# Attention pooling on eight cores: weights and folds shared out anew, the exponential between two ReLUs

### What is the reference?

```python
# query (2048, 128), keys (2048, 200, 128), mask (2048, 200), all weights float32
q = jnp.broadcast_to(query[:, None, :], keys.shape)
att_input = jnp.concatenate([q, keys, q - keys, q * keys], axis=-1)      # 512 wide
h1 = jax.nn.relu(jnp.einsum('bsk,kh->bsh', att_input, W1) + b1)          # 64 wide
h2 = jax.nn.relu(jnp.einsum('bsh,hg->bsg', h1, W2) + b2)                 # 64 wide
scores = (jnp.einsum('bsg,go->bso', h2, W3) + b3)[..., 0]
scores = jnp.where(mask == 0, -1e9, scores)
weights = jax.nn.softmax(scores, axis=-1)
output = jnp.einsum('bs,bsd->bd', weights, keys)                         # (2048, 128)
```

### What does the change do?

VectorE makes the weights of 112 rows, two blocks fewer. The other 144 rows are made by columns, 41 on GpSimd and 23 on ScalarE: seven before ScalarE's first bias, the others in steps 0 to 9, between the first and the second ReLUs. Chunks 1 to 3 get a fold each, so that there are 13. The rest of the mask comes in two loads, of chunks 3 to 7 ahead of the keys of chunk 5, and of chunks 8 to 15 ahead of those of chunk 8; before, it was one load ahead of chunk 6. The exponential runs after the first half of the second ReLU and not ahead of both.

```diff
--- before.py
+++ after.py
@@ -28,7 +28,9 @@
 
 SC = S + 1
 RING = 7
-MASK_AFTER, MASK_FIRST = 5, 3
+MASK_AFTER = 5
+MASK_LOADS = [(0, 3), (3, 8), (8, 16)]
+MASK_AT = {1: 5, 2: 8}
 PIECES = [(0, 0, 4), (0, 4, 8), (0, 8, 12), (0, 12, 16), (1, 0, 8), (1, 8, 16), (2, 0, 8), (2, 8, 16)]
 
 
@@ -49,11 +51,13 @@
 PARAMS = IS2_AT + 1
 
 WE_SINGLE, WE_BLOCK = 16, 8
-WE_ROWS = 128
+WE_ROWS = 112
 WE_BLOCKS = (WE_ROWS - WE_SINGLE) // WE_BLOCK
 WE_START, W3_AFTER = 8, 3
 
-SLICES = (34, 42, 50, 57, 64)
+POOL_H = 41
+ACT_H = {-1: (41, 48), 0: (48, 50), 1: (50, 52), 2: (52, 54), 3: (54, 57), 5: (57, 60), 7: (60, 62), 9: (62, 64)}
+SLICES = (28, 35, 41)
 
 BURST = 2
 BANKS = 4
@@ -112,7 +116,7 @@
 
 
 
-FOLDED = [8 * n for n in range(4, 14)]
+FOLDED = [8 * n for n in range(1, 14)]
 FOLD, FOLD_LATER = S // 4, 6
 
 
@@ -217,7 +221,7 @@
 
         early_loaded = sem("early_loaded")
         params_loaded = sem("params_loaded")
-        mask_loaded = [sem("first_mask_loaded"), sem("rest_mask_loaded")]
+        mask_loaded = [sem(f"mask_loaded{part}") for part in range(len(MASK_LOADS))]
         first_keys = [sem(f"first_keys{i}") for i in range(len(PIECES))]
         keys_loaded = [sem(f"keys_loaded{i}") for i in range(RING)]
         w1_ready = sem("w1_ready")
@@ -235,6 +239,7 @@
         we_rows = sem("we_rows")
         block_product = sem("block_product")
         we_slice = sem("we_slice")
+        act_slice = sem("act_slice")
         l1_done = sem("l1_done")
         relu1_done = sem("relu1_done")
         l2_done = sem("l2_done")
@@ -264,7 +269,8 @@
         @block.sync
         def _(sp):
 
-            def load_mask(part, n0, n1):
+            def load_mask(part):
+                n0, n1 = MASK_LOADS[part]
                 for q in range(QUADS):
                     sp.dma_start(mask_sb[32 * q:32 * q + R4 * PARTS, n0:n1, :],
                                  mask[q * R4 * PARTS:(q + 1) * R4 * PARTS, n0:n1, :]).then_inc(mask_loaded[part], 16)
@@ -274,10 +280,11 @@
                 sp.dma_start(ring[:, n, i0 * S:i1 * S], keys[n][:, i0 * S:i1 * S]).then_inc(first_keys[i], 16)
                 if i == MASK_AFTER:
                     sp.wait_ge(mask_cleared, 1)
-                    load_mask(0, 0, MASK_FIRST)
+                    load_mask(0)
             for n in range(PIECES[-1][0] + 1, NCH):
-                if n == RING - 1:
-                    load_mask(1, MASK_FIRST, NCH)
+                for part, at in MASK_AT.items():
+                    if n == at:
+                        load_mask(part)
                 if n >= RING:
 
                     sp.wait_ge(rows_summed, summed_through(8 * (n - RING + 1) - 1))
@@ -329,7 +336,7 @@
                 for h in range(h0, h1):
                     ins = nc.gpsimd.tensor_scalar(we[:, WE_ROWS:, h], q_t[:, WE_ROWS:], w4[:, h:h + 1], w_key[:, h:h + 1],
                                                   ALU.mult, ALU.add)
-                if h1 == H:
+                if h1 == POOL_H:
                     ins.then_inc(we_slice, 1)
 
             def split_parts(n):
@@ -388,7 +395,7 @@
             done = 0
             for n in range(NCH):
 
-                upto = SLICES[n] if n < len(SLICES) else H
+                upto = SLICES[n] if n < len(SLICES) else POOL_H
                 if done < upto:
                     weights(done, upto)
                 done = upto
@@ -408,6 +415,15 @@
             act.dma_start(par[:, EARLY:], params[:, EARLY:]).then_inc(params_loaded, 16)
 
 
+            def columns(h0, h1):
+                for h in range(h0, h1):
+                    ins = nc.scalar.activation(we[:, WE_ROWS:, h], q_t[:, WE_ROWS:], ACT.Identity,
+                                               scale=w4[:, h:h + 1], bias=w_key[:, h:h + 1])
+                if h1 == H:
+                    ins.then_inc(act_slice, 1)
+
+            act.wait_ge(w1_ready, 2)
+            columns(*ACT_H[-1])
             act.wait_ge(params_loaded, 16)
             act.wait_ge(qw_done, 1)
             nc.scalar.activation(bias1[:, :], ps_2[0][:, 0:B // 2], ACT.Identity,
@@ -484,12 +500,14 @@
                     fold_copy(k)
                 for k in helped_at(t, 0):
                     help_copy(k)
-                for n in range(NCH):
-                    if t == l3_step(n):
-                        exps(n)
-                if 1 <= t <= NSTEP:
-                    for half in range(2):
+                if t in ACT_H:
+                    columns(*ACT_H[t])
+                for half in range(2):
+                    if 1 <= t <= NSTEP:
                         relu2(t - 1, half)
+                    for n in range(NCH):
+                        if half == 0 and t == l3_step(n):
+                            exps(n)
 
                 for k in helped_at(t - 1, 1):
                     help_sum(k)
@@ -524,6 +542,7 @@
                     pe.wait_ge(we_rows, weights_made(k))
                 elif 4 * k == WE_ROWS:
                     pe.wait_ge(we_slice, 1)
+                    pe.wait_ge(act_slice, 1)
                 if k >= 2:
 
                     pe.wait_ge(relu1_done, k - 1)
@@ -665,7 +684,7 @@
             for b in range(W3_AFTER, WE_START):
                 block_of_weights(b)
 
-            later = {6: [8], 7: [9, 10], 8: [11], 9: [12, 13]}
+            later = {6: [8], 7: [9], 8: [10], 9: [11]}
 
             def softmax(n, op):
 
@@ -674,8 +693,9 @@
                 if op == 0:
                     dve.wait_ge(l3_done, n + 1)
                     dve.wait_ge(filled, n + 1)
-                    if n in (0, MASK_FIRST):
-                        dve.wait_ge(mask_loaded[n > 0], 16 * QUADS)
+                    for part, (n0, _) in enumerate(MASK_LOADS):
+                        if n == n0:
+                            dve.wait_ge(mask_loaded[part], 16 * QUADS)
                     nc.vector.copy_predicated(sc[:, b, :], mask_sb[:, n, :],
                                               ps_b[BANK["scores", n][0]][:, 0:S]).then_inc(masked, 1)
                 elif op == 1:
```

### What does the profiler show before the change?

The page is one execution under the profiler, slowest core; times in us unless marked ns, Lnnn a source line. Parts: engine busy times, 40 slices in busy tenths (PEclk is TensorE's granted clock), DMA queues, the critical chain, the costliest instruction groups (busy, mean ns, idle before and its releaser), DMA issues.

```text
span 137.7 us, 5639 instructions; the slowest of 8 cores (132.5 to 137.7 us)
## 1 busy us (share of the span) xinstructions
PE 113.8 (83%) x1547; PEld 65.0 (47%) x1547; DVE 121.3 (88%) x567; ACT 96.3 (70%) x256; POOL 98.6 (72%) x204
## 2 busy tenths in 40 slices
PE   4669786849989899998999969999999999865050
PEld 1145443426545565654556546666555556432010
DVE  1599999999998989896988958898999999999984
ACT  0144782927777776897887849898988989864282
POOL 7699999694989696338484838485858685878860
PEclk9999999999999999999999999999999999999755
DMA  3999999999999999988766766484900000000000
GB/s 68 178 272 301 329 330 325 357 330 323 286 184 349 412 316 276 315 256 316 231 265 181 301 216 271 112 364 130 372 7 5 2 5 5 5 0 0 2 5 21
DMA packets 3822, 27.62 MB, mean 201 GB/s; under 512 B 624, under 2 KB 880, under 8 KB 2080
## 3 DMA queue, kind: packets, MB, share of 16 engines
q1 hardware_dynamic: 3648, 27.22, 61.5%
q10 hardware_dynamic: 144, 0.04, 0.1%
HBM read 27.13 MB, written 0.13 MB: 198 GB/s over the span
## 4 chain that ended last, share of the span: by engine, by line
PE 38%; DVE 35%; issue 19%; DMA 3%; DVEq 2%; ACT 1%; ACTq 0%
DVE junk L699 18%; PE ps L534 17%; PE ps L546 9%; PE ps_b L590 8%; DVE we L632 6%; PE ps_b L573 4%; DMA par<-params 3%; DVE w_sb L661 3%; DVE we L625 2%; DVE sc L679 2%; DVE we L640 2%; DVE nmax L683 1%; ACT pr L444 1%; DVEq L698 1%; DVEq L692 0%
## 5 line engine op out<-in xcount | busy, mean ns | idle before, releaser
L699 DVE SCALAR_TENSOR_TENSOR junk<-ring,ps_b 128x200 f32<-128x200 f32 x220 | 80.4, 424 | 3.0 <-PE ps_b L590 2.7
L534 PE MATMUL ps<-ring,we 128*64 128x200 f32 x512 | 53.4, 350 | 4.3 <-DVE we L625 1.8
L425 ACT ACTIVATE h<-ps,bias 128x200 f32<-128x200 f32 x128 | 45.1, 431 | 6.5 <-PE ps L534 5.9
L534 PEld LDWEIGHTS ps<-ring,we 128*64 128x64 f32 x512 | 35.8, 141 | 17.8 <-issue 13.5
L435 ACT ACTIVATE h<-ps,par 128x400 f32<-128x400 f32 x64 | 34.5, 596 | 3.1 <-PE ps L546 2.8
L590 PE MATMUL ps_b<-parts,sel 64*64 64x201 bf16 x492 | 25.1, 261 | 9.0 <-DVE junk L699 4.3
L546 PE MATMUL ps<-h,par 64*64 64x400 f32 x256 | 30.5, 505 | 1.7 <-ACT h L435 1.6
L330 POOL TENSOR_SCALAR we<-par,w_key 128x128 f32<-128x128 f32 x64 | 29.6, 563 | 0.0
L590 PEld LDWEIGHTS ps_b<-parts,sel 64*64 64x64 bf16 x492 | 12.2, 106 | 32.2 <-issue 31.9
L340 POOL TENSOR_SCALAR high<-pr,par 128x201 bf16<-128x201 f32 x16 | 7.0, 438 | 18.6 <-DVE pr L686 18.6
L699 DVE DVE_READ_ACCUMULATOR junk<-ring,ps_b 128x1 f32 x220 | 18.3, 83 | 0.0
(11 more groups left out here) (43 smaller groups left out, 77.9 us busy)
## 6 DMA issues: line engine op xcount, KB each, us to landing
ring<-keys SPq DMA_DIRECT2D x13, 1600.0 KB, 12.0
ring<-keys SPq DMA_DIRECT2D x4, 800.0 KB, 13.6
ring<-keys SPq DMA_DIRECT2D x4, 400.0 KB, 7.7
mask_sb<-mask SPq DMA_DIRECT2D x4, 121.9 KB
par<-params SPq DMA_DIRECT2D x1, 256.0 KB, 3.8
out<-out_t SPq DMA_DIRECT2D x2, 64.0 KB, 4.0
mask_sb<-mask SPq DMA_DIRECT2D x4, 28.1 KB
par<-params ACTq DMA_DIRECT2D x1, 37.0 KB, 4.0
```

The source lines that it names most:

```text
L425: ins = nc.scalar.activation(h1[:, t % 2, j, u * S:(u + 1) * S], ps_1[k % 2][:, u * S:(u + 1) * S], ACT.Relu, bias=bias1[:, 2 * k + u:2 * ...
L534: mm = pe.matmul(ps_1[k % 2][half * H:(half + 1) * H, u * S:(u + 1) * S], we[:, r, :], ring[:, n % RING, i * S:(i + 1) * S], start=True, s ...
L699: nc.vector.scalar_tensor_tensor(out=junk[:, m % JUNK, :], in0=ring[:, n % RING, i * S:(i + 1) * S], scalar=bank[:, j * SC + S:(j + 1) * S ...
```

### How long did it take before?

| | before |
|---|---|
| time, median of 2 | 138.9 us (138.28 to 139.52) |
| profiled execution, its time | 139.26 us |
| span of the slowest core (core 5); of all cores | 137.7 us; 132.5 to 137.7 us |
| busy: PE, DVE, ACT, POOL | 113.8, 121.3, 96.3, 98.6 us |
| 20 to 30 us: PE, DVE, ACT, POOL | 6.74, 9.90, 5.82, 8.75 us |
| 50 to 60 us: PE, DVE, ACT, POOL | 10.00, 8.68, 7.57, 5.04 us |
| 100 to 110 us: PE, DVE, ACT, POOL | 9.96, 9.46, 8.78, 6.66 us |
| HBM read | 27.13 MB, 198 GB/s over the span |
| ScalarE, one bias pass of 128x128 | 0.37 us |
| ScalarE's idle time before exponentials (L444) | 14.4 us in all; 2.66 before the first, 3.28 before the second |

### Did it help?

Slower: a run takes 2.7% more time than it did.

The changed kernel takes 143.09 us (median of 11 runs, 141.75 to 144.93), the kernel before 138.53 us (10 runs, 138.05 to 139.70). The ratio is 1.0271, 95% interval 1.0227 to 1.0315: slower by 2.7%, where 135.7 us was forecast.

What follows compares the result with a forecast made beforehand. The prediction took VectorE, making rows of layer-1 weights, to bound the start, where the change acts first. From 138.9 us it took 2.3 (start) and 1.5 (folds) and added 0.6 (later exponential): 135.7 us, range 133.8 to 137.6.

Steps and rivals of the forecast that it cites:

- the price of this place, 0.6 us in all: Steady stage: exponential about 0.3 us later where ReLU or fold's copy fills ScalarE first; 0.6 us lost net.
- some five chunks: The stage that VectorE bounds, the only chunks where the later exponential was counted, at 0.6 us.
- the filled gap: ScalarE's idle time ahead of the exponential, filled by other work; what it gives back is already taken off the 0.6 us.
- the strongest way to the other side: Exponential late by a whole ReLU, 0.55 us, in 14 chunks: 7.7 us delay less 3.8 gained, 142.8 us; no separate chance.
- Three more folds: Steady stage: three more chunks with a fold gain at most 2.0 us, counted as 1.5 because TensorE was busy.
- its 0.66 us for a chunk: Steady stage, between third layers: 7.00 us without a fold, 6.34 with one, so each new fold gains 0.66.
- 2.3 us at the start: Start: two blocks fewer on VectorE and an earlier ReLU together gain 2.3 us.
- the part of 1.8 us: Start: TensorE's first broadcast no longer waits for the last block of layer-1 weights, 1.8 us gained.
- The part of 0.5 us for the ReLU: Start: the ReLU ahead of the exponential lets TensorE's layer 2 begin some 0.5 us earlier.
- ScalarE's 23 columns: At 0.37 us each, some 8.5 us, mostly inside ScalarE's waits of 2.7 and 3.3 us before the first exponentials.
- the mask's two loads: Splitting the rest of the mask's load was said to cost nothing visible.

### Why was the prediction wrong?

It forecast 135.7 us, 2% faster; the kernel became 2.7% slower (143.09 against 138.53 us), and slower by over 2% had been given a chance of 0.04.

- **The main cause is the exponential's new place on ScalarE, behind the first half of the second ReLU.** Put alone into the kernel before, this order makes it 1.7% slower (interval 0.5 to 3.0%); with it alone undone, the changed kernel falls from 1.027 to 1.010 of before. VectorE works in order and its reciprocal stands and waits for the exponential (8.1 us in 15 waits, where the group had 1.4 us of idle time in all), and a chunk, from one mask of VectorE to the next, takes 6.75 us where it took 6.34. With the reciprocal moved behind two more rows, and the exponential still between the ReLUs, the kernel took 139.57 us, ratio 0.999, and a chunk 6.17 us: it is VectorE's standing still that costs.
- **The step that failed is the price of this place, 0.6 us in all.** The prediction said that the exponential would come 0.3 us later, that some five chunks, those that VectorE bounds, would feel it, and that the filled gap would give something back. ScalarE was idle for 0.27 us ahead of the exponential, between it and a fold's copy; a ReLU of 0.59 us doesn't fit in there. On core 5 the exponential comes 0.35 to 0.42 us later in ten of the 16 chunks and later still in three, and a chunk is longer by as much, 0.41 us, to the end of the steady stage and not in five chunks only. The length of a chunk there is set by a loop of maximum, exponential, reciprocal and VectorE's rows, and TensorE's broadcasts wait for these rows (9.9 us in 16 waits, 4.3 in three before). The prediction named just this as the strongest way to the other side, at 142.8 us. What it lacked is what decides where it happens: with the order alone changed in the kernel before, the exponential is late from chunk 2 on (counted from 0) only where a fold's copy stands ahead (0.92 to 0.93 us behind the maximum's start, and 0.51 where none does).
- Not all of it shows in the time. Seven intervals of 0.41 us would be 2.9 us; from the mask of chunk 8 to that of chunk 15, counted from 0, it took 2.05 us more (47.02 against 44.97 us, medians of the cores) with the new order than with it undone. Part of the delay presumably falls together with stalls that were there anyway.
- **Three more folds were to bring 1.5 us; with 13 there is no gain.** At the end some units are helped (GpSimd multiplies their rows and ScalarE sums them), and they reuse the folds' two buffers in turn. So ScalarE's copy of the first helped unit waits for a fold by the parity of their number: with 13 it waits 3.7 us for the last one, holds up the last exponential behind it, and from the last mask to the end it takes 13.3 us and not 12.4. With the exponential first, 13 folds gave 1.010 of the time before, 12 gave 0.998 and ten 1.002. The prediction took its 0.66 us for a chunk from two intervals, 7.00 and 6.34 us. It left out a third on the same core, 57.21 to 64.43, which has a fold and took 7.22; on four of the other cores that interval takes 6.34 or 6.35 from mask to mask, so the difference is real in the kernel before. Where the new folds fall, from the second to the sixth mask, the median core took 29.9 us with ten folds and 29.0 with 12 or 13, within a spread of 3 to 4 us over the cores: at most some 0.9 us, and 12 folds against ten differ by 0.4% with intervals that overlap.
- **Two blocks fewer, and the ReLU ahead of the first exponential, were to bring 2.3 us at the start. They bring 1.4 us there, and it is lost again.** From the first to the second mask it takes 6.03 us where it took 7.40, and TensorE's wait for the last block is gone, so the part of 1.8 us was right in kind. The part of 0.5 us for the ReLU doesn't show: with the exponential first it takes the same 6.03 us, and with the order alone changed 7.39. (These are medians; on some cores of the variants, with a late first mask, it took 7.4 to 8.8 us.) With the exponential first and ten folds, what is gained is lost in two places. The first mask starts at 22.5 us and not 21.3 (medians of the cores): on five cores, where four small copies of VectorE took 4.7 to 5.2 us, it starts at 22.2 to 23.8 us, and these cores' spans are 135.1 to 139.0 us; on the three others it starts at 20.0 to 20.4 us, and they take 131.9 to 132.8. The time is that of the slowest core, so this can cost what the earlier start brings; it wasn't tried by itself. And from the second to the sixth mask it takes 29.9 us and not 28.8. Between 20 and 62 us the kernel before has no wait of TensorE for keys on any core; the changed one has 0.3 to 1.5 us on five of eight, as here on core 6, with waits in the middle of a group of products that no semaphore explains ("issue"):

```profile
PE ps_b L609 <- issue: 2.2, 3, 1.6
PE ps L553 <- issue: 1.6, 1, 1.6
PE ps L553 <- DMA ring<-keys: 1.5, 1, 1.5
```

  The median of the cores is 2.7 us of such issue waits, and 0.8 us before. The DMA engines are full in this stage (share 0.96 to 1.00 from 20 to 60 us on all cores of both). The waits for keys fit a TensorE that is early and catches up with the keys; the issue waits follow the loading of instructions, as the last section shows, but what makes them longer and more frequent was not tried and stays open.
- **ScalarE's 23 columns** were taken at 0.37 us each, from a pass over 128x128. Seven in a row took 3.03 us, 0.43 each, and all 23 kept ScalarE busy for 11.1 us and not 8.5. The prediction had them fall mostly into waits. In chunks 2 and 3 they stand behind a fold's copy and ahead of the exponential: with the exponential ahead of both ReLUs it still came after 0.92 and 0.86 us and not 0.51, and with ten folds, without these two copies, after 0.51. That is 0.4 us in each of two chunks. What the rest of them costs, and what the mask's two loads cost, which the prediction took at nothing, was not tried by itself; with all of them, the exponential first and 12 folds, the kernel is as fast as before (0.9984, 0.9929 to 1.0039).

In sum, of the 2.7%, undoing the exponential's place takes away 1.7%, and taking away the odd fold some 1.2%, about half of which is seen in the end; what is left of the change is level with the kernel before.

### What carries over to other kernels?

A gap of an engine is room only if the next instruction behind it is not what another engine, working in order, waits for; compare the filler's length with the gap in each kind of repeat (here with and without a fold's copy), and then the whole loop's period over all repeats, not the busy shares. When an engine stands before a short in-order step, try to move the step as well as the work of the others: putting the reciprocal two rows later was worth 2.7% here (ratio 0.999 to before, where the changed kernel has 1.027), and putting the exponential back 1.7%. And where buffers alternate by a count, look at what a changed count, odd for even, does to the last user.

### What did the runs show of the hardware that was not expected?

Four copies of 64x3 elements on VectorE, at 12 to 17 us, take 1.6 to 1.9 us together on some cores and 4.3 to 5.2 us on others of the same execution, in the changed kernel and its variants; in the kernel before it is 1.7 to 1.8 or 3.3 to 4.0 us (up to 4.7 with the exponential's place alone changed). In the changed kernel it was one core of eight, in its variants two to five. One copy alone is held, while GpSimd makes its columns with no gap between them. In the changed kernel, core 5 (first VectorE, then GpSimd; 14 columns, 6.89 us, so 0.49 us each):

```profile
12.42 5.20 DVE L680 COPY w_sb<-par 64x3 f32<-64x3 f32 x4
```

```profile
11.51 6.89 POOL L337 TENSOR_SCALAR we<-par,w_key 128x144 f32<-128x144 f32 x14
```

The longest of the four took 4.05 us, the time of eight columns. The Trainium skill, page "SBUF — State Buffer", section "Who interferes with whom", says that a copy of VectorE can run in a mode that takes a port pair it shares with GpSimd, if its operands allow it, and that whoever issues first holds the pair for the whole instruction while the other is blocked. That the copy is held while GpSimd works agrees; but it was held for some eight of GpSimd's instructions, and not only for the one that had issued first. That GpSimd's columns are the cause is inferred from the overlap and was not tried. The first mask follows these copies: in the changed kernel it starts at 19.9 to 21.0 us on the seven cores where they are short, and at 23.6 us on the one where they are long.

The waits of TensorE that no semaphore explains come at nearly the same distance behind the loading of instructions. On core 6 of the changed kernel, first TensorE, then the queue of instructions from 35.7 to 37 us (packets, MB, share of the 16 engines); the packet, of 16 KB, starts at 35.80:

```profile
38.41 0.90 PE L553 MATMUL ps<-ring,we 128*64 128x200 f32 x8 [1.56 <-issue]
```

```profile
q8 instruction: 1, 0.02, 5.2%
```

Such packets come 5 to 13 us apart, mostly 7 to 8. Of the waits of this kind over 0.4 us between 20 and 118 us, all 21 on the eight cores of the changed kernel end 2.2 to 2.7 us after the start of the last such packet, and all 18 of the kernel before 2.3 to 4.2 us after it. So TensorE seems to stand without instructions until a new block has arrived. That keys which fill the DMA engines delay the block would fit the longer waits of the changed kernel; no run tried it.
